# Another queue and a later place for one 2 MB weight load, and a later place for a block of constants, in a two-layer gated cross-attention kernel

## The chip, the cores and the metric

The kernel runs on one core of a Trainium2 chip. The core has five engines, each with its own instruction stream: TensorE (PE, matmuls), VectorE (DVE), ScalarE (ACT), GpSimd (POOL) and SyncE (SP). SP, ACT and POOL also issue transfers (DMAs), which 16 DMA engines of the core carry out. The metric is the device time of one execution in microseconds (us), lower is better. Each kernel is run several times, and one execution is taken with the hardware profiler; the rows below are of that one.

## The reference

Sixteen sequences of 128 tokens with 256 features each go through two layers. A layer adds a gated cross-attention (queries from the normalised tokens, keys and values both the 64 features of the context) and then a gated feed-forward part. In layer 0 the attention has 4 groups of 4 heads and an output projection, and the feed-forward part keeps 2 of every 4 hidden values; in layer 1 it has 8 groups of 4 heads and no projection, and the feed-forward part is a mixture of 8 experts and a shared one.

```python
x = x + tanh(g_xattn[0]) * L0_xattn(layernorm(x), ctx, ctx, Wc, bc)
x = x + tanh(g_ffn[0])   * L0_ffn(layernorm(x), w_gate, w_up, w_down)
x = x + tanh(g_xattn[1]) * L1_xattn(layernorm(x), ctx, ctx)
x = x + tanh(g_ffn[1])   * L1_ffn(layernorm(x), gate_w, gate_b, w1, w2, w3, sw1, sw2, sw3)

# L0_ffn, x: [16, 128, 256]
h = silu(x @ w_gate) * (x @ w_up)            # [.., 1024]
y = sparsify_2to4(h) @ w_down                # [.., 256]
```

## The kernel before, in words

**Units.** A unit is one layer for one sequence; there are 32. Units 0 to 3 are layer 0 of sequences 0 to 3, then layer 1 of sequence i and layer 0 of sequence i + 4 take turns, and four units of layer 1 end the program. A unit has four parts: `attention_1` (norm, transposed queries `qt`, scores once for their maxima, the maxima turned into `mt`), `attention_2` (scores again with the maxima subtracted, exponentials, values, projection), `ffn_1` and `ffn_2`. Neighbouring units overlap.

**Order.** Every engine's order is fixed ahead by tables of numbers (`TIMES`, and `OWN` for the first and last units): `merge` sorts the steps of all units, and some single steps (`once`), by their numbers. The numbers are only keys to sort by; at run time an engine does the next step as soon as the semaphores it waits for are there. Two of the single steps on POOL are `late_constants`, which clears and fills the buffers that layer 1 needs first in unit 4, and `load_w13`, which issues the load of the experts' first weights after it has waited for the up weights (`ld_up`).

**Keys by way of DRAM.** The score product takes each key as two parts in a rounded format, high (`kh`) and low (`kl`), in three rows for each feature. They reach that form through a scratch tensor `kd` in DRAM. At the start SP loads the context of the first four sequences (`kt_raw`, 64 partitions), ACT rounds it to `kh`, DVE takes the rest into `kl`, and SP stores three pieces of 128 KB to `kd` (line 515, semaphore `scratch_head`). SP then loads tokens and context of sequence 1, waits in `load_k0(0)` (line 491) until all three stores have landed, and issues eight small loads from `kd` (line 496), four for unit 0 and four for unit 1. PE's first score product needs the first four.

**What else loads at the start.** ACT issues, right behind its first rounding, the context of the other sequences (line 761, 384 KB), the two halves of the up weights (line 763, two of 1,024 KB, into `work`) and the projection's weights (line 764, 256 KB, into `ot`). The up weights are split by `round_up` on ACT (line 782) and `split_up` on DVE (line 1218), and are first needed by `ffn_1` of unit 0. After the keys, SP's stream goes on in `norm_read`, `keys_read` and `maxima`: tokens of sequence 2, then the two loads of the maxima into `qt` (line 558), which the second scores of unit 0 wait for.

Of the kernel before, what the change touches and what calls it, by code (L numbers as in the profile page):

```python
# [31 lines left out]
def flamingo_block(nc, x, ctx_kv, ctx_t, g_x, g_f, wc_t, bc, w_up, w_down, gate_w_t, gate_b, w13, w2, out):  # L32
    B, T, D = x.shape
    C = ctx_kv.shape[2]
    P = 128
    assert T == P and D == 2 * P and C == 64
    KT = D // P
# [18 lines left out]
    with ctx:  # L56
# [3 lines left out]
        def sem(name):  # L60
            return ctx.enter_context(nc.semaphore(name))
# [104 lines left out]
        S = {n: sem(n) for n in names}  # L166
# [17 lines left out]
        def wait_part(eng, name, n, k):  # L184
# [14 lines left out]
                "one_hot_1": [-39402],  # L199
                "stage_rest": [12627],  # L200
                "load_down": [17189],
                "late_constants": [30203],
                "load_w13": [39445],
                "load_w2": [77963],
            },
# [235 lines left out]
        def merge(name, halves, once=()):  # L441

            steps = []
            for n, (L, i) in enumerate(units):
                for h, half in enumerate(halves):
                    run = half(i, L)
                    next(run)
                    own = OWN[name].get((n, h))  # L450
                    steps += [(t, n, h, run) for t in own or [SLOT * n + t for t in TIMES[name][h, L]]]
            steps += [(TIMES[name][part.__name__][0], -1, 0, part()) for part in once]
            for *_, run in sorted(steps, key=lambda s: s[:3]):
                next(run, None)
# [13 lines left out]
        up_raw = [work[:, 2 * I0 * k:2 * I0 * (k + 1)] for k in range(KT)]  # L468
# [8 lines left out]
        def _(sp):  # L477
# [10 lines left out]
            def load_k0(i, s):  # L488
                if i == 0:
                    sp.wait_ge(S["c_oh"], 2)  # L490
                    sp.wait_ge(S["scratch_head"], 16 * 3)
                elif i == 4:
                    sp.wait_ge(S["scratch_rest"], 16 * 3)
                for g in range(G0):
                    r = BLK0 * (g % 2)
                    sp.dma_start(k0[s][r:r + 3 * HD0, g, :].bitcast(F32),
                                 kd[HD0 * g:HD0 * (g + 1), :, T * i:T * (i + 1)].rearrange("d a t -> (d a) t"))\
                      .then_inc(ld_k0[s], 16)
# [19 lines left out]
            load_ct(1, 1)  # L518
            for i in range(2):
                load_k0(i, i)  # L520

            def first_keys_1():

                for s in range(2):
                    load_cl(s, s)
                sp.wait_ge(S["c_k1"], 2)
                for s in range(2):
                    load_k1(s, s)
# [228 lines left out]
        def _(act):  # L757
# [1 line left out]
            act.wait_ge(S["ld_kt"], 16)  # L759
            act.activation(kh[:, 0:HEAD], kt_raw[:, 0:HEAD], ACT.Copy).then_inc(S["c_kh"], 1)  # L760
            act.dma_start(kt_raw[:, HEAD:], ctx_t[:, HEAD:]).then_inc(S["ld_kt"], 16)
            for k in range(KT):
                act.dma_start(up_raw[k], w_up[k * P:(k + 1) * P, :]).then_inc(S["ld_up"], 16)
            act.dma_start(wc_raw, wc_t.rearrange("(k p) n -> p k n", p=P)).then_inc(S["ld_wc"], 16)

            def prepare():
# [718 lines left out]
```

## Time and profile before

| | us |
|---|---|
| median of 3 runs | 635.26 |
| the three runs | 630.88, 635.26, 635.91 |
| the profiled execution's own time | 633.58 |
| its span, first to last instruction | 631.8 |
| around the span | 1.8 |

| engine | busy us | share of the span |
|---|---|---|
| PE | 563.2 | 89% |
| DVE | 465.2 | 74% |
| ACT | 440.1 | 70% |
| POOL | 248.0 | 39% |

Times in the rows below count from the span's start. "Idle" in a row's brackets is the time in which the engine had nothing to do just before it, and the arrow names what ended that. SPq and ACTq rows are the issuing of a DMA, not its transfer. The profiler counts a matmul's time from start to modelled end, and neighbouring matmuls overlap.

### The profile page before, as it was taken

How to read it: one execution, taken by the hardware profiler on the slowest of the kernel's cores; microseconds unless marked ns; L12 is line 12 of the kernel's file. 1: busy time of each engine (PE TensorE's matmuls, PEld its weight loads, DVE VectorE, ACT ScalarE, POOL GpSimd, SP SyncE). 2: the span in 40 equal slices, each digit the busy share in tenths (PEclk: the TensorE clock that was granted, in tenths of full speed). 3: DMA queues.
4: the chain of work that ended last, by engine and by line, in shares of the span. 5: the costliest groups of instructions: out<-in, count | busy, mean ns of one | idle time of the engine just before them, and what ended most of it. 6: DMA issues, size and time to landing. Idle time of an engine off the chain costs nothing.

```text
span 631.8 us, 10801 instructions
## 1 busy us (share of the span) xinstructions
PE 563.2 (89%) x3536; PEld 444.6 (70%) x3536; DVE 465.2 (74%) x1168; ACT 440.1 (70%) x828; POOL 248.0 (39%) x499
## 2 busy tenths in 40 slices
PE   1358978999999999999999999999999999999986
PEld 0325756677777778787777778787777777777675
DVE  1475888786969697886969686886968687977464
ACT  2355667677786768686777768676777778678962
POOL 3472465451516244352515254352515253442130
PEclk9978899999999999999999999999999999999999
DMA  6291150000000000000000000000000000000000
GB/s 212 64 313 58 32 108 6 17 21 8 19 18 17 19 19 14 15 21 7 20 19 18 19 19 14 16 19 8 18 9 12 8 12 9 11 9 2 10 8 18
DMA packets 23142, 19.99 MB, mean 32 GB/s; under 512 B 8832, under 2 KB 21808, under 8 KB 22576
## 3 DMA queue, kind: packets, MB, share of 16 engines
q1 hardware_dynamic: 20048, 9.47, 5.4%
q0 software_dynamic: 2400, 7.09, 4.0%
q10 hardware_dynamic: 640, 2.75, 1.2%
q8 instruction: 29, 0.48, 0.3%
q14 instruction: 25, 0.20, 0.1%
HBM read 12.80 MB, written 3.67 MB: 26 GB/s over the span
## 4 chain that ended last, share of the span: by engine, by line
PE 62%; ACT 6%; DVE 5%; issue 4%; POOL 0%; DMA 0%; SPq 0%; DVEq 0%; ACTq 0%
PE bank L909 14%; PE bank L912 13%; PE bank L917 10%; PE bank L998 6%; PE bank L911 5%; PE bank L987 5%; PE bank L963 4%; PE bank L959 2%; ACT pt L825 1%; PE bank L1075 1%; DVE pmin L1333 1%; DVE y L1444 1%; ACT ht_hi L874 1%; PE bank L1077 1%; ACT work L850 1%
## 5 line engine op out<-in xcount | busy, mean ns | idle before, releaser
L1268 DVE TENSOR_REDUCE mx<-bank 128x4 f32<-128x512 f32 x192 | 126.9, 681 | 30.3 <-PE bank L959 14.3
L825 ACT ACTIVATE pt<-bank 128x512 f32<-128x512 f32 x192 | 108.4, 606 | 14.2 <-PE bank L987 12.2
L909 PE MATMUL bank<-w_r,at_hi 128*128 128x352 f32 x256 | 89.8, 352 | 3.5 <-DVE ht_lo L1411 2.6
L987 PE MATMUL bank<-qt,k 128*128 128x512 f32 x192 | 75.3, 442 | 11.3 <-DMA qt<-mt 8.7
L912 PE MATMUL bank<-w_r,at_lo 128*128 128x352 f32 x256 | 82.4, 323 | 0.0
L1313 DVE SCALAR_TENSOR_TENSOR work<-bank,cw,work 128x176 f32<-128x176 f32 x128 | 44.3, 395 | 43.8 <-ACT work L891 30.1
L671 POOL TENSOR_SCALAR lose<-lose 128x256 bf16<-128x256 bf16 x32 | 18.7, 586 | 138.6 <-DVE lose L1329 138.1
L874 ACT ACTIVATE ht_hi<-bank 128x512 fp32r<-128x512 f32 (+1 forms) x96 | 50.2, 537 | 30.4 <-PE bank L917 30.3
L1411 DVE TENSOR_TENSOR ht_lo<-bank,ht_hi 128x512 fp32r<-128x512 f32 (+1 forms) x96 | 58.0, 615 | 16.5 <-ACT ht_hi L874 16.4
L917 PE MATMUL bank<-ident,work 128*128 128x128 f32 x336 | 51.0, 276 | 14.1 <-DVE y L1444 9.4
L909 PEld LDWEIGHTS bank<-w_r,at_hi 128*128 128x128 f32 x256 | 48.2, 188 | 20.7 <-ACT work L891 10.4
L917 PEld LDWEIGHTS bank<-ident,work 128*128 128x128 f32 x336 | 39.1, 141 | 25.1 <-issue 14.9
L825 ACT ACT_TABLE_LOAD x30 | 38.5, 1283 | 23.6 <-PE bank L987 23.2
L909 PE MATMUL bank<-up_hi,at_hi 128*128 128x512 f32 x128 | 53.7, 420 | 0.3 <-DVE at_lo L1358 0.2
L917 PE MATMUL bank<-ident,q 128*128 128x128 f32 x256 | 37.7, 290 | 17.0 <-POOL q L639 13.2
L987 PEld LDWEIGHTS bank<-qt,k 128*128 128x128 f32 x192 | 34.3, 195 | 25.4 <-issue 14.2
L909 PE MATMUL bank<-w_r,ht_hi 128*128 128x256 f32 x208 | 51.0, 283 | 0.0
L963 PE MATMUL bank<-k,qt 128*128 128x512 f32 x128 | 49.1, 427 | 1.8 <-ACT qt L812 1.5
L912 PE MATMUL bank<-up_hi,at_lo 128*128 128x512 f32 x128 | 50.6, 395 | 0.0
L911 PE MATMUL bank<-up_lo,at_hi 128*128 128x512 f32 x128 | 50.6, 395 | 0.0
L912 PE MATMUL bank<-w_r,ht_lo 128*128 128x256 f32 x208 | 50.5, 281 | 0.0
L912 PEld LDWEIGHTS bank<-w_r,at_lo 128*128 128x128 f32 x256 | 48.4, 189 | 0.3
(151 smaller groups left out, 1463.7 us busy)
## 6 DMA issues: line engine op xcount, KB each, us to landing
w_r<-in_w POOLq DMA_DIRECT2D x1, 3168.0 KB, 10.7
x<-in_x SPq DMA_DIRECT2D x16, 128.0 KB, 2.1
work<-in_w_up ACTq DMA_DIRECT2D x2, 1024.0 KB, 10.6
k<-kd SPq DMA_DIRECT2D x128, 12.0 KB
out<-y SPq DMA_DIRECT2D x16, 128.0 KB, 1.7
k<-kd SPq DMA_DIRECT2D x64, 24.0 KB, 1.8
w_r<-in_w POOLq DMA_DIRECT2D x1, 1536.0 KB, 6.9
pt<-in_w_down POOLq DMA_DIRECT2D x1, 1024.0 KB, 7.3
```

The source lines that it names most:

```text
L825: act.activation(pt[:, g, :], PV[g % 2][:, :], ACT.Exp, scale=float(HD[L]) ** -0.5)\
L874: act.activation(ht_hi[:, 4 * t:4 * t + cols // P, :], DOWN[b][:, 0:cols].rearrange("p (k t) -> p k t", t=P), ACT.Copy)\
L909: pe.matmul(o, a_hi, w_hi, start=first, stop=False, skip_group_check=free)
L911: pe.matmul(o, a_hi, w_lo, start=False, stop=False, skip_group_check=free)
L912: return pe.matmul(o, a_lo, w_hi, start=False, stop=last, skip_group_check=free)
L917: last = pe.transpose(o[:, P * k:P * (k + 1)], src(k), ident[:, :])
L963: last = pe.matmul(o[:, :], qt[b][:, t, P * j:P * (j + 1)], k_[:, 4 * t:4 * t + 4, :].rearrange("p g t -> p (g t)"), start=True, stop=True)
L987: pe.matmul(PV[g % 2][:, :], k_[:, g, :], qt[b][:, g // (G[L] // 2), :], start=True, stop=True)\
L998: last = pe.matmul(PV[0][BLK * g:BLK * (g + 1), :], vv[:, 4 * t + g, :], pt[:, 4 * t + g, :], start=t == 0, stop=t == tiles - 1, skip_grou ...
L1268: dve.tensor_reduce(o, QK[(1 + m) % 2][:, :].rearrange("p (g t) -> p g t", t=T), AX.X, ALU.max, negate=True).then_inc(S["a_r"], step)
L1313: last = dve.scalar_tensor_tensor(out=hid[b][:, EI * e:EI * (e + 1)], in0=o[:, EI * k:EI * (k + 1)], scalar=cw[b][:, e:e + 1], in1=sg[b][: ...
L1411: dve.tensor_tensor(ht_lo[:, r, :], DOWN[b][:, 0:cols].rearrange("p (k t) -> p k t", t=P), ht_hi[:, r, :].bitcast(F32), ALU.subtract).then ...
```

## The change

The two loads of the up weights leave ACT's stream, where they stood between the rest of the context and the projection's weights, and come into SP's, behind the eight key loads of units 0 and 1. Their sizes, targets and semaphore are the same. And the sort key of `late_constants` on POOL goes from 30203 to 50500.

```diff
@@ TIMES["Pool"]
                 "stage_rest": [12627],
                 "load_down": [17189],
-                "late_constants": [30203],
+                "late_constants": [50500],
                 "load_w13": [39445],
@@ sync
             load_ct(1, 1)
             for i in range(2):
                 load_k0(i, i)
+            for k in range(KT):
+                sp.dma_start(up_raw[k], w_up[k * P:(k + 1) * P, :]).then_inc(S["ld_up"], 16)
@@ scalar
             act.dma_start(kt_raw[:, HEAD:], ctx_t[:, HEAD:]).then_inc(S["ld_kt"], 16)
-            for k in range(KT):
-                act.dma_start(up_raw[k], w_up[k * P:(k + 1) * P, :]).then_inc(S["ld_up"], 16)
             act.dma_start(wc_raw, wc_t.rearrange("(k p) n -> p k n", p=P)).then_inc(S["ld_wc"], 16)
```

The orders of PE and DVE are the same in both kernels. SP's stream at the start, from the wait for the three stores to the maxima of unit 0, stood so before (`k_0` and `k_1` are the key buffers of units 0 and 1, `x_0` takes the tokens of sequence 2, `[waits ...]` names semaphores):

```order
L496 DMA k_0<-kd 48x128 [waits scratch_head,c_oh]
L496 DMA k_0<-kd 48x128 x3
L496 DMA k_1<-kd 48x128 x4
L480 DMA x_0<-in_x 128x256 [waits v0_done,xb_done,a_norm]
L483 DMA ct<-in_ctx_kv 128x64
L558 DMA qt<-mt 2x4x128 [waits a_mt]
L558 DMA qt<-mt 2x4x128
```

and stands so now:

```order
L496 DMA k_0<-kd 48x128 [waits scratch_head,c_oh]
L496 DMA k_0<-kd 48x128 x3
L496 DMA k_1<-kd 48x128 x4
L522 DMA work<-in_w_up 128x2048 x2
L480 DMA x_0<-in_x 128x256 [waits v0_done,xb_done,a_norm]
L483 DMA ct<-in_ctx_kv 128x64
L560 DMA qt<-mt 2x4x128 [waits a_mt]
L560 DMA qt<-mt 2x4x128
```

The up weights (line 522) are issued after the wait for the stores, behind the keys and ahead of the tokens of sequence 2 and the maxima of unit 0, which take the same queue.

POOL's stream around `late_constants` (its first row is the clearing of `q`, its last the second selection on `tie`) stood so before, at the end of that block and behind it; `w_r` is the experts' weights, `f_ve` and `f_rs` the norm of unit 0's feed-forward part, `q<-a_xn` the low queries of unit 2, `xr` its tokens:

```order
L619 AFFINE_SELECT tie<-tie 128x64
L742 DMA w_r<-in_w 128x2x3168 [waits ld_up]
L625 TENSOR_SCALAR f_ve<-f_mv 128x1 [waits f_mvd]
L628 TENSOR_TENSOR f_rs<-f_ve,neg_half 128x1 [waits f_veps]
L639 TENSOR_TENSOR q<-a_xn,q 128x16x16 [waits a_q_hi]
L648 TENSOR_TENSOR xr<-x_0,bcg 128x256 [waits ld_x0]
```

and stands so now, up to the block's first row:

```order
L630 TENSOR_TENSOR a_rs<-a_ve,neg_half 128x1 [waits a_veps]
L744 DMA w_r<-in_w 128x2x3168 [waits ld_up]
L627 TENSOR_SCALAR f_ve<-f_mv 128x1 [waits f_mvd]
L630 TENSOR_TENSOR f_rs<-f_ve,neg_half 128x1 [waits f_veps]
L641 TENSOR_TENSOR q<-a_xn,q 128x16x16 [waits a_q_hi]
L608 MEMSET q 128x1024
```

The block of constants has moved behind the low queries of unit 2 and ahead of that unit's `xr`, and the experts' load, which stood behind the block, comes ahead of it.

## Rows read from the trace of the kernel before

**Rows 1.** The page's parts 1 and 2: busy times, and the granted clock in slices.
```profile
PE 563.2 (89%) x3536; PEld 444.6 (70%) x3536; DVE 465.2 (74%) x1168; ACT 440.1 (70%) x828; POOL 248.0 (39%) x499
...
PEclk9978899999999999999999999999999999999999
```

**Rows 2.** Timeline of PE, start: start us, us, what, [idle before, releaser].
```profile
18.84 1.22 PE L959 MATMUL bank<-k,qt 128*128 128x256 f32 x4 [7.60 <-DMA k<-kd]
...
28.55 1.19 PE L987 MATMUL bank<-qt,k 128*128 128x512 f32 x2 [3.14 <-DMA qt<-mt]
...
42.16 1.19 PE L987 MATMUL bank<-qt,k 128*128 128x512 f32 x2 [2.82 <-DMA qt<-mt]
46.57 1.09 PE L917 MATMUL bank<-ident,q 128*128 128x128 f32 x4 [3.21 <-POOL q L639]
```

**Rows 3.** Timeline of SP, start: start us and length of each issue.
```profile
5.78 0.45 SPq L515 DMA_DIRECT2D kd<-down_lo  x1
...
15.34 3.60 SPq L496 DMA_DIRECT2D k<-kd  x8
...
26.10 1.25 SPq L558 DMA_DIRECT2D qt<-mt  x2
```

**Rows 4.** SP's waits, 0 to 20 us: in total, times, longest.
```profile
SPq L491 <- DMA kd<-down_lo: 7.0, 1, 7.0
```

**Rows 5.** Timeline of ACT, start.
```profile
4.37 1.27 ACTq L763 DMA_DIRECT2D work<-in_w_up  x2
...
11.28 0.60 ACT L812 ACTIVATE qt<-bank 128x512 fp32r<-128x512 f32 x1 [0.26 <-PE bank L917]
...
38.07 3.69 ACT L782 ACTIVATE up_hi<-work 128x2048 fp32r<-128x2048 f32 x2
```

**Rows 6.** DMA issues by line: KB each, median us from issue to landing.
```profile
w_r<-in_w POOLq DMA_DIRECT2D x1, 3168.0 KB, 10.7
x<-in_x SPq DMA_DIRECT2D x16, 128.0 KB, 2.1
work<-in_w_up ACTq DMA_DIRECT2D x2, 1024.0 KB, 10.6
...
pt<-in_ctx_t ACTq DMA_DIRECT2D x1, 384.0 KB, 7.4
...
ot<-in_wc_t ACTq DMA_DIRECT2D x1, 256.0 KB, 12.2
...
kd<-down_lo SPq DMA_DIRECT2D x1, 128.0 KB, 9.5
```

**Rows 7.** Windows: length, busy by engine, granted clock, DMA share, GB/s.
```profile
5.00:7.00 2.00, 0.00 (x0) 0.00 (x0) 1.18 (x3) 0.00 (x0) 0.86 (x3) 1.00 0.28 26
7.00:15.30 8.30, 1.94 (x8) 1.57 (x8) 0.41 (x1) 2.30 (x6) 0.94 (x2) 1.00 0.96 335
8.00:10.00 2.00, 0.70 (x4) 0.73 (x5) 0.00 (x0) 0.54 (x2) 0.79 (x1) 1.00 1.10 257
11.00:15.00 4.00, 0.24 (x2) 0.00 (x0) 0.00 (x0) 0.82 (x4) 0.00 (x0) 1.00 1.02 422
```

**Rows 8.** Timeline of POOL around the constants.
```profile
36.63 0.96 POOL L606 MEMSET q<- 128x1024 f32 x1
...
39.25 0.77 POOL L742 DMA_DIRECT2D w_r<-in_w  x1
40.84 2.16 POOL L625 TENSOR_SCALAR f_ve<-f_mv 128x1 f32<-128x1 f32 x1 [0.82 <-DVE f_mv L1236]
...
45.54 0.78 POOL L639 TENSOR_TENSOR q<-a_xn,q 128x256 f32<-128x256 f32 x1
...
53.64 0.22 POOL L625 TENSOR_SCALAR a_ve<-a_mv 128x1 f32<-128x1 f32 x1 [6.41 <-DVE a_mv L1236]
```

**Rows 9.** Windows at two places of the first units: the clock beside PE's load.
```profile
43.00:45.00 2.00, 0.35 (x1) 0.00 (x0) 2.00 (x1) 1.47 (x3) 1.92 (x2) 0.50 1.06 425
54.00:56.00 2.00, 2.00 (x11) 1.65 (x10) 0.88 (x2) 0.91 (x2) 0.00 (x0) 1.00 0.03 8
```

## The prediction

> **What bounds the kernel now.** I read the page first: PE is busy 89% of the span and at full clock in almost every slice, but the clock line reads 7 and 8 in slices 4 to 6, so the first units run otherwise than the rest [rows 1]. Everything that the change touches lies there, so the next view was the timeline of PE up to 50 us. PE turns the first queries, then waits 7.60 us for the keys of unit 0 and starts the first score product at 18.84; later it waits for the maxima of units 0 and 1, and at 46.57 for POOL's low queries of unit 2 [rows 2]. PE's work behind that is in a fixed order and nearly gapless, so a start that comes some us earlier should carry over to the end. What ends the first wait: SP's timeline shows the keys issued at 15.34 [rows 3], and SP's waits say why: 7.0 us for the last of the three stores to the scratch tensor [rows 4]. That store was issued at 5.78 and took 9.5 us to land, against 2.1 us for a load of the same 128 KB later in the run [rows 6]. Between 7.0 and 15.3 us the DMA engines were busy throughout and moved 335 GB/s, that is 8.3 x 335 = 2.78 MB [rows 7]. The up weights, 2 x 1,024 KB = 2.10 MB, issued at 4.37, were most of that [rows 5, 6]. So the stores share the engines with a load that nobody needs before 38.07, where ACT begins to round it [rows 5].
>
> **Part 1, the up weights leave the first stores' neighbourhood.** Removed from ACT: two issues, 1.27 us [rows 5]. ACT's next step waits for the normalised tokens, so this saves nothing by itself. What counts is what is left for the DMA engines while the stores are out: three stores of 128 KB (0.39 MB), the rest of the context (0.39 MB) and the projection's weights (0.26 MB), together 1.05 MB. The engines' share was low from 5 to 7 and full after that, so I start them at 7.0; and from 8 to 10, when such smaller pieces were in the mix, they were full at 257 GB/s [rows 7]. 1.05 MB / 257 GB/s = 4.1 us, so the third store lands near 7.0 + 4.1 = 11.1 instead of 15.34: **4.2 us earlier**. The ends: if only stores and context count (0.79 MB) and the rate is the 422 GB/s of the window from 11 to 15, it lands at 8.9, a gain of 6.4; if the tokens and contexts of sequence 1 (another 0.2 MB, same queue) push in as well, at 11.9, a gain of 3.4; and if SP's queue itself holds the stores, not the up weights, the gain goes to nothing. No row shows such a store without the up weights beside it. I take 4.2, since the mix from 8 to 10 is the nearest thing to what is left.
>
> The wait behind it then moves as a block: issue of keys to first score was 18.84 - 15.34 = 3.5 us, so the first score comes at 11.1 + 3.5 = 14.6. The queries are ready at 11.28 + 0.60 = 11.88 [rows 5], so keys stay the last to arrive, and the most that any faster store could give is 18.84 - 11.88 = 7.0 us. Projection weights, which took 12.2 us to land, and the rest of the context, 7.4 us [rows 6], shared the same crowd and come earlier too; nothing in VectorE's preparation should be later relative to the keys than it was.
>
> **Part 2, the up weights behind the keys.** On SP they are issued after the eight key loads: 11.1 + 3.60 = 14.7, done at 14.7 + 1.27 = 16.0. SP's next steps wait for unit 0's values and then for its maxima, which stood at 26.10 [rows 3] and come at 21.9 if all moves by 4.2; the two issues hide in that wait. The transfer is 2.10 MB at 422 GB/s = 5.0 us, and a 128 KB load shows 2.1 us from issue to landing, nearly all of it not data. So it lands near 14.7 + 2.1 + 5.0 = 21.8, just as the maxima of unit 0 are issued into the same queue: I take a delay of 0, and the price if it lands late stands with the second rival. Rounding wants it at 38.07 - 4.2 = 33.9, so 12 us of cover remain there.
>
> The Trainium skill, page "DMA: Bandwidth & Descriptors", section "Issuing engines are not separate DMA queues", speaks against a gain from the queue as such: DMAs started by different engines end on the same 16 DMA engines and interleave, so another issuer saves only issue time. By that alone the sum would be 0. The rows bear the rule out (ACT's load and SP's stores did share: 9.5 us for 128 KB), and what is left for a gain is the later time of the issue.
>
> **Part 3, the late constants.** They take 36.63 to 39.25 on POOL, 2.6 us, ahead of the experts' load [rows 8]. Taking them away there frees nothing on the path: the next step, `f_ve` at 40.84, came after 0.82 us of idleness for VectorE's result. Put behind the low queries of unit 2 (which end at 45.54 + 0.78 = 46.3) they delay that unit's `xr` and values by 2.6 us, and these are POOL's last steps before 6.41 us of idleness up to 53.64; so 2.6 of 6.4 us are used. The buffers are first needed in unit 4, long after. Cost 0; without this cover it would be 2.6.
>
> The experts' load is issued 2.6 us earlier against its neighbours, at 36.63 - 4.2 = 32.4. Its wait for the up weights (21.8) is long over, so nothing queues behind it. It may slow the maxima of unit 1, for which PE waits at 42.16, but those have 46.57 - (42.16 + 1.19) = 3.2 us of slack, since PE then waits for POOL's low queries anyway [rows 2]. Bounds: 0, or at worst PE holds until the whole 10.7 us transfer [rows 6] is over, 32.4 + 0.8 + 10.7 = 43.9, plus 1.19: 45.1, still ahead of 46.57, but only 1.5 us of the gain would be left. Nearest row: the same maxima already shared with that load before and waited 2.82 us. I take 0.
>
> **Sum.** -4.2 + 0 + 0 = -4.2 us. The profiled execution took 633.58 (631.8 of span, 1.8 around it), so its like would take 629.4; the median of the three runs, 635.26, lies 1.7 above it and the runs spread over 5.0. I take the middle of the two as the base, 634.4, and forecast **630.2**.
>
> **Rivals.**
> *More than that.* The stores land at 8.9, because the engines work faster on what is left: 6.4 us, time 628.0 (at the limit of 7.0, 627.4). For it: only 2.1 us for a lone 128 KB load. Against it: the engines moved little before 7.0 although the last store had been issued at 5.78 and the others before it [rows 3, 7].
> *The wait moves along with the load.* The up weights take as long as they did before, 10.6 us from issue; the second one, issued at 15.4, lands at 26.0, and the maxima of unit 0, behind it in the same queue, reach PE some 1.2 us later (as from their issue's end, 27.35, to 28.55 [rows 2, 3]), at 27.2. Of the gain 1.4 us remain: 633.0. For it: one queue, the same engines. Against it: the 10.6 us were in company with 1.05 MB that is gone by then. The skill's rule above is this rival's. The same time, or 634.4, comes out if the change doesn't do what it says, because the stores wait behind SP's own small loads.
> *Slower.* The clock. PE ran at half clock, 0.50, from 43 to 45, where it had little to do, and at 1.00 from 54 to 56, where it was busy without a break [rows 9]. With the start moved, the low stretch can come to lie over such dense work; each us of it then takes two. It decides from 4.2 us of dense work more at half clock than before; over 8 us of it, the time is 634.4 - 4.2 + 8 = 638.2. For it: what PE does ahead of that low stretch changes in its gaps. Against it: the gap that is cut, ahead of 18.84, was at full clock [rows 7], and later gaps keep their lengths.
>
> **How the numbers follow.** The forecast (gain of 3 to 6 us) gets 0.55, more than that 0.17, the wait that moves along or nothing at all 0.22, slower 0.06. The range, 626.5 to 635.5, holds the first three with the bounds and about 1 us of spread between runs at the lower end; it leaves out the clock case and the top of the third. About 1%, 6.35 us, is what a measurement of this kernel can tell from no change. Faster by more than that needs the first rival or the upper end of the forecast with some luck in the clock: 0.20. Slower by more than that has only the clock: 0.05. Within it: 0.75.
>
> **What the changed profile would show.** If I am right: SP's key loads issued near 11 instead of 15.34, PE's wait for keys 3 to 4 us instead of 7.60, first score near 14.6, the up weights landed before the maxima of unit 0 are issued, PE's wait for those maxima still about 3 us, 46.57 become about 42.4, and the same distance at the end of the span. Wrong: keys issued at 14 or later (the stores weren't held by the up weights); PE's wait for the maxima of unit 0 well over 3.14 us (the wait moved along); POOL's constants showing up as the releaser of PE or of VectorE between 42 and 55; or a longer stretch of half clock.

## The result, and the profile after

The changed kernel took 638.43 us (median of 20 runs, 634.54 to 639.40), the kernel before 634.53 (20 runs, 630.88 to 637.54); the ratio, taken from the means (637.38 and 634.77), is 1.0041, 95% interval 1.0022 to 1.0060. So it is 0.4% slower by the means and 0.6% by the medians, within the 1% that was called no change, and not the 4.2 us faster that were forecast. The medians lie further apart because 11 of the 20 runs of the changed kernel took 638.3 us or more, while its profiled execution took 635.51. That execution has a span of 633.7 us, against 631.8 before, and the first thing to see is how well its start went. The timeline of SP and the DMA issues of the changed kernel, the lines that answer to [rows 3] and [rows 6]:

```profile
5.89 0.45 SPq L515 DMA_DIRECT2D kd<-down_lo  x1
...
11.08 3.60 SPq L496 DMA_DIRECT2D k<-kd  x8
14.72 0.90 SPq L522 DMA_DIRECT2D work<-in_w_up  x2
...
21.43 1.27 SPq L560 DMA_DIRECT2D qt<-mt  x2
...
33.31 1.06 SPq L560 DMA_DIRECT2D qt<-mt  x2
```

```profile
w_r<-in_w POOLq DMA_DIRECT2D x1, 3168.0 KB, 13.6
...
work<-in_w_up SPq DMA_DIRECT2D x2, 1024.0 KB, 6.0
...
kd<-down_lo SPq DMA_DIRECT2D x1, 128.0 KB, 5.1
```

The third store to the scratch tensor lands 5.1 us after its issue instead of 9.5, the keys are issued at 11.08 (11.1 was forecast), and the up weights need 6.0 us instead of 10.6. Then PE's timeline, the answer to [rows 2]:

```profile
14.19 1.22 PE L959 MATMUL bank<-k,qt 128*128 128x256 f32 x4 [2.84 <-DMA k<-kd]
...
23.90 1.19 PE L987 MATMUL bank<-qt,k 128*128 128x512 f32 x2 [3.13 <-DMA qt<-mt]
...
44.97 1.19 PE L987 MATMUL bank<-qt,k 128*128 128x512 f32 x2 [10.51 <-DMA qt<-mt]
47.01 1.09 PE L917 MATMUL bank<-ident,q 128*128 128x128 f32 x4 [0.84 <-ACT q L805]
```

First score at 14.19 instead of 18.84, maxima of unit 0 at 23.90 instead of 28.55, with the same wait: 4.65 us were won and kept so far. Then PE waits 10.51 us for the maxima of unit 1, where it waited 2.82, and the whole gain is gone. POOL's timeline, the answer to [rows 8], shows what was issued meanwhile (`pt<-in_w_down` is the load of the down weights, 1,024 KB, `w_r<-in_w` that of the experts' weights, 3,168 KB):

```profile
30.44 0.97 POOL L739 DMA_DIRECT2D pt<-in_w_down  x1
...
31.97 0.75 POOL L744 DMA_DIRECT2D w_r<-in_w  x1
35.96 2.16 POOL L627 TENSOR_SCALAR f_ve<-f_mv 128x1 f32<-128x1 f32 x1 [3.23 <-DVE f_mv L1236]
...
40.65 0.79 POOL L641 TENSOR_TENSOR q<-a_xn,q 128x256 f32<-128x256 f32 x1
41.39 0.94 POOL L608 MEMSET q<- 128x1024 f32 x1
```

In the kernel before, SP issued the maxima of unit 1, and POOL the down weights, at these times:

```profile
38.19 1.06 SPq L558 DMA_DIRECT2D qt<-mt  x2
```

```profile
35.10 0.98 POOL L737 DMA_DIRECT2D pt<-in_w_down  x1
```

Without the constants ahead of it, the experts' load is issued at 31.97, 1.3 us before the maxima of unit 1 (33.31). Before, it was issued at 39.25, 1.1 us behind them (38.19). It ends at 31.97 + 13.6 = 45.6, and PE gets the maxima at 44.97. PE also stood still over this time, and two windows of the changed kernel (columns as in [rows 7]) show what its clock did:

```profile
36.00:44.00 8.00, 0.00 (x0) 0.00 (x0) 7.49 (x6) 1.33 (x2) 7.86 (x16) 0.50 1.10 421
44.00:53.00 9.00, 6.83 (x24) 3.77 (x24) 0.69 (x1) 3.62 (x7) 0.89 (x3) 0.50 0.12 34
```

Not one matmul from 36 to 44, DMA engines full at 421 GB/s, the granted clock at 0.50, the lower of its two levels, and it stays there through the 6.83 us of matmuls that follow up to 53. Following PE's one small transpose of the maxima in each unit (line 970) through both traces gives the distance between the kernels by unit: -4.65 in unit 0, -4.87 in unit 1, +1.06 in unit 2, +1.56 in unit 3, and between 1.4 and 1.9 from there to the end.

### The profile page after: what moved, and what is told of

Its sections match the earlier page's. It is cut to its first block, busy times and chain, and to the rows that moved or that the text cites. A ratio compares the mean times of both kernels' runs of the same rounds, so it can differ in the third digit from the quotient of the medians.

```text
span 633.7 us, 10801 instructions
## 1 busy us (share of the span) xinstructions
PE 563.6 (89%) x3536; PEld 444.5 (70%) x3536; DVE 466.8 (74%) x1168; ACT 439.9 (69%) x828; POOL 247.6 (39%) x499
## 4 chain that ended last, share of the span: by engine, by line
PE 59%; DVE 7%; ACT 5%; issue 4%; DMA 1%; POOL 1%; SPq 0%; DVEq 0%; ACTq 0%
PE bank L909 13%; PE bank L912 12%; PE bank L917 9%; PE bank L998 6%; PE bank L987 5%; PE bank L911 5%; PE bank L963 4%; PE bank L959 2%; PE bank L1075 1%; ACT pt L825 1%; DMA qt<-mt 1%; DVE mx L1268 1%; DVE pmin L1333 1%; DVE y L1444 1%; ACT ht_hi L874 1%
## 5 line engine op out<-in xcount | busy, mean ns | idle before, releaser
L998 PE MATMUL bank<-pt,v 128*32 128x512 f32 x384 | 48.8, 611 | 0.0
## 6 DMA issues: line engine op xcount, KB each, us to landing
w_r<-in_w POOLq DMA_DIRECT2D x1, 3168.0 KB, 13.6
```

Source lines behind the costliest of these rows:

```text
L998: last = pe.matmul(PV[0][BLK * g:BLK * (g + 1), :], vv[:, 4 * t + g, :], pt[:, 4 * t + g, :], start=t == 0, stop=t == tiles - 1, skip_grou ...
```

## The experiments

Each was measured beside runs of the kernel before on the same chip; the groups of runs were on different chips, and the kernel before took 635.83, 635.75 or 634.11 us there (medians). Theory A: the experts' load, let ahead of the maxima by the constants' move, holds them, and the up weights' move is good. Theory B: the wait comes with the up weights' move.

**Each edit alone.** First the up weights alone:

```diff
-                "late_constants": [50500],
+                "late_constants": [30203],
```

> Only the up weights moved, the constants at their old place. Theory A (the experts' load, issued ahead of unit 1's maxima because the constants no longer stand before it, holds those maxima; the up weights' move is good): PE's wait for the maxima of unit 1 is back near 2.8 us (10.5 with both edits), unit 2 starts 4 to 5 us earlier than before the change, span about 627.2, ratio to before about 0.993. Theory B (the wait belongs to the up weights' move: SP's queue or the denser traffic of an earlier start; the constants are innocent): the wait stays near 10 us and the ratio is 1.00 or above.

Then the constants alone:

```diff
 (kernel before)
-                "late_constants": [30203],
+                "late_constants": [50500],
```

> Only the constants moved, the up weights on ACT as before. Theory A: the experts' load is issued near 36.6, 1.5 us ahead of the maxima of unit 1 (38.2), which land only with its end, near 49; PE's wait for them is about 10 us and unit 2 is some 5 us later than before: ratio about 1.008. Theory B: the wait stays near 2.8 us and the ratio is 1.00.

The up weights alone: 633.30 us against 635.83, ratio 0.9962 (0.9941 to 0.9983). The constants alone: 640.76, ratio 1.0095 (1.0066 to 1.0125). By the means that is 2.7 us faster and 5.7 us slower, 3.0 slower together, beside the 2.6 of both edits. PE's timelines, of the up weights alone and then of the constants alone:

```profile
37.58 1.19 PE L987 MATMUL bank<-qt,k 128*128 128x512 f32 x2 [3.21 <-DMA qt<-mt]
41.81 1.08 PE L917 MATMUL bank<-ident,q 128*128 128x128 f32 x4 [3.03 <-POOL q L641]
```

```profile
17.07 1.22 PE L959 MATMUL bank<-k,qt 128*128 128x256 f32 x4 [5.70 <-DMA k<-kd]
...
47.83 1.19 PE L987 MATMUL bank<-qt,k 128*128 128x512 f32 x2 [10.37 <-DMA qt<-mt]
49.87 1.09 PE L917 MATMUL bank<-ident,q 128*128 128x128 f32 x4 [0.84 <-ACT q L805]
```

The long wait goes with the constants, 3.21 against 10.37 us, and B falls. The up weights alone keep 4.98 us in unit 2, but end only 2.5 us ahead in the medians; 4 to 5 had been expected. That second shortfall had to be explained too. In the profile the lead falls to 0.92 us by unit 5, while half clock is granted from 59.6 to 66.4, 83.5 to 86.9 and 104.0 to 107.4 us, where the first profile of before has only 64.9 to 68.3 in that stretch.

**The experts' load out of the way.**

```diff
-                "load_w13": [39445],
+                "load_w13": [50600],
```

> Both edits, and the experts' load set behind the late constants on POOL, so that it is issued near 42 instead of 32. Theory A: nothing large stands before the maxima of unit 1, PE waits under 2.8 us for them, the 4.7 us of the start are kept, ratio about 0.992; PE needs the experts' weights only near 105 us, so the later load costs nothing. Theory B: the wait for the maxima stays long and the ratio stays at 1.00 or above.

632.22 us, ratio 0.9946 (0.9926 to 0.9965). PE waits 3.68 us for the maxima, against "under 2.8" expected, and is 5.18 us ahead in unit 2. A again, but 3.6 us arrive of 5.

**Half of the load.**

```diff
+                "load_w13_rest": [50600],
...
-                pool.dma_start(w13_r[:, :, 0:2 * I1], ...)
+                pool.dma_start(w13_r[:, 0, 0:2 * I1], w13[0:P])...
...
+            def load_w13_rest():
+                pool.dma_start(w13_r[:, 1, 0:2 * I1], w13[P:2 * P])...
```

> Both edits, and only the first half of the experts' load (1,584 KB) at its early place, the second half behind the constants. Tells how the maxima are held. If they wait until the bytes issued ahead of them are done, half the bytes hold them half as long: they land near 38 to 39 instead of 44.9, PE's wait is 4 to 5 us instead of 10.5, POOL's low queries of unit 2 are then the last to come again, and the ratio is about 0.993. If a large load of any size holds them for as long, or something else does, the wait stays near 10 us and the ratio near 1.004.

```profile
41.26 1.19 PE L992 MATMUL bank<-qt,k 128*128 128x512 f32 x2 [6.90 <-DMA qt<-mt]
```

PE's wait is 6.90 us and ends at 41.26, 3.7 us before 44.97. At the 421 GB/s of the window above, the 1.62 MB left out take 3.9 us, so the wait is shorter by about the time of the bytes left out. It was longer than expected (PE starts at 41.26, not 38 to 39; PE's queries of unit 2 again come behind ACT, at 43.30), and the ratio is 0.9980 (0.9960 to 1.0000).

**Pieces of the load, and nothing large ahead.** The early load in three pieces by columns, with rows a third as long:

```diff
-                pool.dma_start(w13_r[:, :, 0:2 * I1], ...)
+                for c in range(0, 2 * I1, 1056):
+                    pool.dma_start(w13_r[:, :, c:c + 1056], ...)
```

> The changed kernel with the experts' load at its early place in three pieces by columns: same bytes, rows of 4,224 bytes instead of 12,672, the last piece issued about with the maxima. Theory L by bytes: the maxima wait until at least the first two pieces are done, PE starts on them at 41 us or later. Rival (the long rows hold the engines, smaller ones let a small load in between): PE starts on them before 39 us.

```profile
42.75 1.19 PE L989 MATMUL bank<-qt,k 128*128 128x512 f32 x2 [7.75 <-DMA qt<-mt]
```

PE started on the maxima at 42.75 after 7.75 us (one run, 634.81 us). That is the time that theory L gave (41 or later), but not for its reason: the second piece landed only at 43.2 and the third at 45.7, so PE had the maxima before the bytes ahead of them were done. Then the experts' and the down weights both behind the constants:

```diff
-                "load_down": [17189],
+                "load_down": [50550],
...
-                "load_w13": [39445],
+                "load_w13": [50600],
```

> As the run with the experts' load behind the constants, and the load of the down weights (1,024 KB) moved there too, so that no large load stands before the maxima of unit 1. Theory L (a small load of SP's lands with the end of the large loads that POOL had issued before it: in all runs so far PE got the maxima within 1.2 us of that end): PE's wait for them falls from 3.7 to 1 to 2 us, as for the maxima of unit 0 or 2. Rival: the wait of 3 to 4 us belongs to SP's own queue (key loads of unit 2 ahead of it), then it stays. The time is about that of the run it is compared with (0.9946), since POOL's low queries come last there in either case.

PE's timeline there:

```profile
36.52 0.98 PE L987 MATMUL bank<-qt,k 128*128 128x512 f32 x2 [1.11 <-DMA qt<-mt]
42.65 1.09 PE L917 MATMUL bank<-ident,q 128*128 128x128 f32 x4 [5.15 <-POOL q L641]
```

The wait falls from 3.68 to 1.11 us, so the key loads of unit 2, which stand ahead of the maxima in SP's own queue here too, do not hold them by themselves. The time does not follow: 633.57 us against 634.11, ratio 0.9994 (0.9974 to 1.0014), where 0.9946 had been expected. PE now waits 5.15 us for POOL instead, so nothing is won. Why 0.5% is lost against the late load is open in part: the two runs had different chips and different draws of the start (first score at 15.17 here, 14.28 there), and the experts' weights end later, at 60.5.

Put together, PE gets the maxima of unit 1 near the end of the last large POOL load issued before them, in all runs but that with three pieces:

| run | last large load ahead, issue + landing | its end | PE starts on the maxima |
|---|---|---|---|
| before | down weights, 35.10 + 7.3 | 42.4 | 42.16 |
| up weights alone | down weights, 30.42 + 7.5 | 37.9 | 37.58 |
| experts' load late | down weights, 30.52 + 7.1 | 37.6 | 38.05 |
| constants alone | experts' weights, 34.85 + 13.2 | 48.1 | 47.83 |
| both edits | experts' weights, 31.97 + 13.6 | 45.6 | 44.97 |
| half early | experts' first half, 31.61 + 10.2 | 41.8 | 41.26 |
| three pieces | experts' third piece, 33.6 + 12.1 | 45.7 | 42.75 |
| both loads late | none | | 36.52, issued up to 35.32 |

The single packets of the DMA engines, which the trace also keeps, show how they are held. The two loads of maxima are 20 packets: 16 rows of 512 bytes and four writes of 4 bytes to a semaphore. With the experts' load ahead they pass in two interleaved series of ten, and a packet of a series follows the last one after just the time that one packet of the experts' load takes:

| run | packet of the experts' load | maxima, first packet to end of the last | apart in a series | PE starts |
|---|---|---|---|---|
| both edits | 12,672 B, 0.51 us | 38.74 to 44.41 | 0.47 to 0.51 | 44.97 |
| constants alone | 12,672 B, 0.51 us | 42.17 to 47.37 | 0.47 to 0.52 | 47.83 |
| half early | 12,672 B, 0.51 us | 38.77 to 40.45 | 0.50, at the end 0.02 | 41.26 |
| three pieces | 4,224 B, 0.20 us | 39.31 to 42.21 | 0.19 to 0.20 | 42.75 |

So the loads take turns, and each small packet pays for a large one: ten turns of 0.5 us are most of the 5.7 us. With half of the load the large packets run out after three or four turns, and the rest pass 0.02 us apart; with short rows a turn is short. That the maxima come with the end of the whole load is thus no rule: ten turns happen to use up what is left of its 16 rows for each engine. From the end of the issue (34.4) to the first packet another 4.4 us pass (4.8 with half of the load, 4.4 with pieces), and no run shows what fills them; with both loads late the first packet moves at 35.40, when the second load is hardly issued.

**The clock.** What eats a part of the 5 us that the start wins? Theory C: half clock in PE's gaps. Extra matmuls that nobody reads keep PE at work in its gaps of units 1 to 3 (the expectations say 37; the edit and both traces have 41):

```diff
+            def fill(k_, count):
+                r = up_hi[:, 0, 0:512] if k_ is None else k_[:, 0:4, :].rearrange("p g t -> p (g t)")
+                for _ in range(count):
+                    pe.matmul(DOWN[1][:, :], r[:, 0:P], r, start=True, stop=True)
...
+                if n == 2:
+                    fill(k0[1], 9)
                 wait(pe, "a_q_hi", n)
...
+                fill(k_, {1: 10, 2: 4, 3: 4}.get(n, 0))
                 pe.wait_ge(ld_m[b], 32 * use(n))
...
+                    if g == 2:
+                        fill(k_, {2: 4, 3: 2}.get(n, 0))
...
+                if n in (2, 3):
+                    wait(pe, "f_out", n - 2)
+                    fill(None, 4)
                 wait(pe, "f_norm", n)
```

> The kernel before, with 37 extra score-shaped matmuls into an idle bank, placed ahead of PE's waits in units 1 to 3 (ahead of the maxima, of the low queries of unit 2, of exponentials and norms); they add work that nobody uses and are short enough to end about when the wait does. Theory C (what the start gains is partly given back through TensorE's clock, which falls to half in the gaps of units 1 to 5): the half-clock stretches at 41 to 51 and 65 to 69 us go or shorten, the time falls by 1 to 3 us, ratio 0.996 to 0.998. Theory N (the clock is no part of it): ratio 1.000 or above. It is also the base for the next run.

> Both edits, the experts' load behind the constants, and the same 37 extra matmuls. Theory C: without the half-clock stretches (without the extra matmuls 36 to 46, 60 to 67, 84 to 87 and 104 to 108 us) the 4.7 us of the start reach the end; it is 4 to 5 us faster than the previous run, ratio to before near 0.990. Theory N: the shortfall (3.4 of 4.7 to 5 us arrived) has another cause, and the distance to the previous run stays at 3.4 us or less.

The kernel before with them: 632.63 us against 635.75, ratio 0.9959 (0.9940 to 0.9978). Both edits, the experts' load late and the extra matmuls: **629.96 us, ratio 0.9916 (0.9889 to 0.9942)**, the best version and ahead of both kernels. Windows from 30 to 120 us (columns as in [rows 7]), of the kernel before, of the late load without the extra matmuls, of before with them, of the late load with them:

```profile
30.00:120.00 90.00, 73.50 (x403) 53.19 (x402) 66.55 (x139) 54.86 (x94) 43.88 (x77) 0.92 0.34 96
```

```profile
30.00:120.00 90.00, 73.79 (x391) 54.18 (x391) 68.11 (x140) 53.40 (x88) 43.58 (x76) 0.87 0.30 86
```

```profile
30.00:120.00 90.00, 81.98 (x455) 59.59 (x453) 69.19 (x144) 56.44 (x95) 45.67 (x79) 0.98 0.35 96
```

```profile
30.00:120.00 90.00, 80.89 (x451) 59.20 (x447) 72.82 (x150) 57.34 (x97) 46.51 (x80) 0.98 0.31 88
```

The granted clock is the column before the last two: 0.92, 0.87, 0.98, 0.98. With it held, the last two kernels are 3.0 us apart in their first score (17.84 and 14.83), 3.0 us in unit 2 and 2.7 at the end of the span (629.4 and 626.7), so what the start gains does reach the end. The distance is not the 4 to 5 us that were expected, since the start itself differed by 3.0 in this pair.

**Both kernels once more.**

> The kernel before, looked at once more. In the run with only the constants moved the first score came at 17.07 us, 1.8 us earlier than in the first profile of before, though nothing ahead of it differs. If the landing of the three stores varies from run to run, the first score comes at another time than 18.84 here (17 to 19), and the places of half clock differ from those of the first profile; if it does not vary, it comes at 18.8.

> The changed kernel, looked at once more. Its 20 times fall into two groups, 634.5 to 636.7 and 638.3 to 639.4, and the profile was of the first group. PE's wait for the maxima of unit 1 should be 10 to 11 us again in either group (it is fixed by the order of the transfers), and the first score near 14.2. If this run falls into the second group, theory C expects more half-clock stretches than the two of the first profile (36 to 53 and 67 to 70 us), behind 80 us.

Before: 636.53 us, first score at 18.43, half clock in four stretches (39 to 49, 66 to 70, 87 to 90, 107 to 111 us), where the first profile had two. After: 636.94, just above the first group that the expectation names and with two stretches like the first profile (36 to 53 and 67 to 71 us), first score at 14.49, PE's wait for the maxima of unit 1 11.27 us. The second group was not met in a profile, but every run records its mean granted clock, and it parts the 20 runs: the nine from 634.5 to 636.7 had 0.983 to 0.987, the eleven from 638.3 to 639.4 had 0.976 to 0.981. The kernel before shows the same bond. Runs at equal clock, mean us:

| granted clock | before | experts' load late | both edits |
|---|---|---|---|
| 0.986 to 0.990 | 633.8 (25 runs) | 630.4 (3) | 635.2 (1) |
| 0.983 to 0.985 | 635.8 (12) | 632.3 (4) | 635.5 (8) |
| 0.975 to 0.981 | 636.8 (19) | 633.4 (3) | 639.0 (11) |

At equal clock the late load is 3.4 to 3.5 us ahead in each row. That is about what the start gains on average: first scores at 17.07, 17.84, 18.43 and 18.84 us in the four profiles with the up weights on ACT (mean 18.0), at 14.1 to 15.2 in the eight with them on SP (mean 14.4). The changed kernel is level with the kernel before in the middle row (635.5 against 635.8) and 2.2 us behind in the last, which has 11 of its 20 runs against 19 of 57. No profile is of such a run, so where those 2.2 us go is not shown.

## Why the prediction was wrong

**Right.** The stores were held by the up weights: keys issued at 11.08 against 11.1, first score at 14.19 against 14.6, and at 14.16 with the up weights alone. That 11.08 meets 11.1 so closely is in part luck: the 267 GB/s from 7 to 11 us are near the 257 that were taken, but the engines had already moved 119 GB/s from 5 to 7 us, where the sum has nothing, and that made up for bytes that it leaves out. The maxima of unit 0 were not late (3.13 us of wait against 3.14), so the wait did not move along with the up weights. The rule of the Trainium skill, page "DMA: Bandwidth & Descriptors", section "Issuing engines are not separate DMA queues", that DMAs of different engines interleave on the same 16 DMA engines, agrees with this: the last store took 9.5 us beside ACT's load and 5.1 without it. That the later issue counted and not the other queue, as the prediction read it, was argued; no run changed one without the other. The constants' own 2.6 us cost nothing on POOL. The base of 634.4 was well taken (634.53 measured). The 4.65 us at the start were a good draw: by the first scores of all profiles the usual gain is 3.6, below the 4.2 of the sum.

**The step that failed** is the last one of part 3: the experts' load, issued 2.6 us earlier, "may slow the maxima of unit 1, ... I take 0". It cost 5.9 us, from -4.87 in unit 1 to +1.06 in unit 2. The prediction had the right place and two faults in its reading. One: it took the 2.82 us of wait before as proof that the maxima had shared the engines with that load and come through. They had not taken turns with it: they were issued 1.1 us ahead of it, and their last ten packets passed from 41.11 to 41.31, at most 0.03 us apart, while the last of the down weights came in. The constants were a delay of 2.6 us that kept a 3.2 MB load behind a 4 KB one, and moving them turned the order round. Neither order nor diff of PE or SP shows that, only the two issue times beside each other, 38.19 and 39.25.

Two: even the worst case, "ahead of 46.57, but only 1.5 us of the gain would be left", was too mild. PE started on the maxima at 44.97 where it set 43.9, since the load took 13.6 us from its issue and not 10.7: it was issued 1.5 us behind the down weights. And the slack was counted to POOL's low queries alone. Between the maxima and PE's queries of unit 2 stand an exponential and the second rounding of those queries on ACT, which its order puts behind that exponential:

```profile
45.84 0.60 ACT L825 ACTIVATE pt<-bank 128x512 f32<-128x512 f32 x1 [8.51 <-PE bank L987]
46.33 0.54 ACT L805 ACTIVATE q<-a_xn 128x256 fp32r<-128x256 f32 x1
```

So PE came to its queries at 47.01, behind ACT (line 805), 0.44 us later than before the change.

**The clock**, the rival for the slower side, was real as a second term: the extra 7.7 us of wait lengthened the low stretch from 41 to 51 us to 36 to 53, over dense matmuls up to 53 us; within unit 2 the kernel falls back by another 0.6 us (from 0.44 at the queries to 1.06). Runs of the changed kernel at 0.976 to 0.981 are 3.5 us slower than those at 0.983 to 0.985. Its price of 8 us was too high, and that its 638.2 lies beside the measured 638.43 is luck: it needs the full gain of 4.2 us and no wait for the maxima. It would not have made the change slower alone: with the up weights alone it took a part of the gain, not all.

**Open.** Why the clock's stretches fall differently from run to run, and what the slower runs of the changed kernel lose. A step of 0.4 to 0.6 us near 314 us, where PE waits for one load of maxima (0.69 us in the late load's profile), in the kernels with the up weights on SP and in none of the four profiles without. And what holds the maxima for the 4.4 us before their first packet; the turns behind it are shown.

## What to carry to other kernels

A step that merely delays a large load can be what lets a small, urgent one go first: before moving any work ahead of a DMA issue, put the issue times of all queues in that stretch side by side, and price a reversal through every engine that stands between it and the next common wait. With half of the load the maxima were free when its packets ran out; with the whole of it they paid about ten turns of one large packet each, and 4.4 us ahead of them. A wait's length says nothing of whom it shared with; look at when it ended and what ended at that time. And a gain in a stretch with gaps is worth what the clock leaves of it: compare runs at equal granted clock, and see whether the gaps can be filled.

## What the runs showed of the hardware that was not expected

Two loads of 4 KB, issued 1.3 us behind a load of 3.2 MB by another engine, needed 10.6 us from the end of their issue (34.4) to PE's start (44.97). The page "DMA: Bandwidth & Descriptors" of the Trainium skill, section "Queues, rings and completion order", says that each DMA engine takes turns between the queues that have work, a packet at a time. The trace agrees: from 38.74 on, one packet of 512 or 4 bytes moved for each packet of 12,672 bytes (0.51 us). Turns did not bring the small loads through early, since a turn lasts as long as the other queue's packet: with rows a third as long the 20 packets took 2.9 us instead of 5.7.

The 41 extra matmuls made the kernel before 0.4% faster (ratio 0.9959): work that nobody reads paid for itself, with the clock granted to PE from 30 to 120 us at 0.98 instead of 0.92.

The landing of the three stores to the scratch tensor varied with an unchanged start: over four profiles SP came to issue the keys, which wait for it, at 13.94, 14.70, 15.30 and 15.34 us.
